# Rotary attention block: one of three channel tiles of a depthwise convolution on TensorE, and one block of outputs later in the loop

## The edit

The middle tile of the convolution moves from VectorE to TensorE: for each tap four matmuls with 64x64 diagonal weights, one for each quadrant of the array, add up in two further PSUM banks (`C`); ScalarE adds the bias and copies them into `CV`. The ring has five banks instead of six. VectorE keeps the first tile's taps for the odd images and the third tile's for the even ones. The convolution's matmuls of a pair stand between the pieces of the following even image, those of the last pair behind the last image. The second matmul of an output projection takes its lines from the new layout. In `attend_rot` the last product of a unit moves behind the first group of transposes of the next.

```diff
--- before.py
+++ after.py
@@ -1607,7 +1607,7 @@
 
 def prepare_rot(nc, sems, name, x_in, stream_out, w, gavg, part_rows, v_rows):
 
-    RING, BLOCKS = 6, 3
+    RING, BLOCKS = 5, 3
     PIECES = 2 * GROUPS
     TILES_N = 3
     N_TAPS = TAPS * TAPS
@@ -1636,12 +1636,11 @@
         return AT[n] % RING
 
 
-    HEAD_TAPS = N_TAPS // 2 + 1
-    TAPS_ODD = [(0, k) if a == 0 else (1, k) for k in range(N_TAPS) for a in range(2) if a == 0 or k < HEAD_TAPS]
-    TAPS_EVEN = [(2, k) if a == 0 else (1, HEAD_TAPS + k) for k in range(N_TAPS) for a in range(2)
-                 if a == 0 or HEAD_TAPS + k < N_TAPS]
+    TAPS_ODD = [(0, k) for k in range(N_TAPS)]
+    TAPS_EVEN = [(2, k) for k in range(N_TAPS)]
     TAP_AT = {n: i for i, n in enumerate(TAPS_ODD + TAPS_EVEN)}
-    PAIR_TAPS = TILES_N * N_TAPS
+    PAIR_TAPS = 2 * N_TAPS
+    GRID = ((0, 0), (1, 1), (0, 1), (1, 0))
 
     with ExitStack() as ctx:
         def sb(n, shape, dt=F32):
@@ -1651,6 +1650,7 @@
             return sems.enter_context(nc.semaphore(f"{name}_{n}"))
 
         T = ctx.enter_context(nc.psum_tensor(f"{name}_T", [P, RING, BANK], F32))
+        C = ctx.enter_context(nc.psum_tensor(f"{name}_C", [P, 2, BANK], F32))
         mean_ps = ctx.enter_context(nc.psum_tensor(f"{name}_mean", [P, BANK], F32))
         X = sb("X", [HALF, 2, 2, TOKENS])
         XN = sb("XN", [HALF, 2, 2, TOKENS])
@@ -1676,6 +1676,9 @@
         one_line = sb("one_line", [1, P])
         lw = sb("lw", [P, TILES_N, N_TAPS])
         lb = sb("lb", [P, TILES_N])
+        lw_mid = sb("lw_mid", [P, N_TAPS, 64])
+        lb_mid = sb("lb_mid", [P, 2])
+        wo_mid = sb("wo_mid", [P, 2, CHANNELS])
         wo = sb("wo", [P, TILES_N, CHANNELS])
         bo = sb("bo", [HALF, 2])
         gavg_sb = sb("gavg", [HALF, HALF])
@@ -1705,10 +1708,13 @@
         v_stored = [sem(f"v{s}_stored") for s in range(2)]
         taps = sem("taps")
         y_stored = sem("y_stored")
+        convolved = sem("convolved")
+        conv_kept = sem("conv_kept")
         pool_set = sem("pool_set")
         out_of = {"act": t_act, "dve": t_dve}
         const = ((cos, "cos"), (sin, "sin"), (sign, "sign"), (bqk, "bqk_all"), (bqkr, "bqkr_all"), (wv, "wv_all"),
-                 (bv, "bv_tiles"), (bv_line, "bv_line"), (lw, "lw_tiles"), (lb, "lb_tiles"), (wo, "wo_tiles"), (bo, "bo"))
+                 (bv, "bv_tiles"), (bv_line, "bv_line"), (lw, "lw_tiles"), (lb, "lb_tiles"), (wo, "wo_tiles"), (bo, "bo"),
+                 (lw_mid, "lw_mid"), (lb_mid, "lb_mid"), (wo_mid, "wo_mid"))
         CONSTS = 16 * (len(const) + 2 * GROUPS)
         SETUP = 2
 
@@ -1848,12 +1854,30 @@
                 free(n)
                 if odd == 0 and m == 0 and t == 0:
                     pe.wait_ge(taps, PAIR_TAPS * (p + 1))
+                    pe.wait_ge(conv_kept, 2 * (p + 1))
                 alone(pe)
-                for k, (j, lines) in enumerate(((1, slice(64, P)), (2, slice(0, P))) if odd else
-                                               ((0, slice(0, P)), (1, slice(0, 64)))):
-                    last = nc.tensor.matmul(T[0:HALF, slot(n)], wo[lines, j, m * HALF:(m + 1) * HALF],
-                                            CV[lines, p % 2, j, t * BANK:(t + 1) * BANK], start=k == 0, stop=k == 1)
+                nc.tensor.matmul(T[0:HALF, slot(n)], wo[:, 2 * odd, m * HALF:(m + 1) * HALF],
+                                 CV[:, p % 2, 2 * odd, t * BANK:(t + 1) * BANK], start=True, stop=False)
+                lines = slice(64 * t, 64 * t + 64)
+                last = nc.tensor.matmul(T[0:HALF, slot(n)], wo_mid[lines, odd, m * HALF:(m + 1) * HALF],
+                                        CV[lines, p % 2, 1, odd * BANK:(odd + 1) * BANK], start=False, stop=True)
                 last.then_inc(t_ready, 1)
+
+            def convolve(p, first, count):
+
+                if first == 0:
+                    pe.wait_ge(t_act, TALLY[("vc", p, 1, 1)])
+                    need(pe, conv_kept, 2 * p)
+                alone(pe)
+                for k in range(first, first + count):
+                    dy, dx = divmod(k, TAPS)
+                    for i, t in GRID:
+                        lines, y = slice(64 * i, 64 * i + 64), dy + 16 * t
+                        last = nc.tensor.matmul(C[64 * t:64 * t + 64, i], lw_mid[lines, k],
+                                                VP[lines, p % 2, 1, y:y + 16, dx:dx + SIDE],
+                                                start=k == 0, stop=k == N_TAPS - 1)
+                if first + count == N_TAPS:
+                    last.then_inc(convolved, 1)
 
             def outputs(p):
                 for odd in range(2):
@@ -1875,12 +1899,16 @@
                     for h in range(2):
                         for what in ("qk", "qkr"):
                             rotated(what, b, g, h)
+                        if b and not odd:
+                            first = N_TAPS * (2 * g + h) // PIECES
+                            convolve(p - 1, first, N_TAPS * (2 * g + h + 1) // PIECES - first)
                     if g == 1 and b + 1 < IMAGES:
                         mean(b + 1)
                 for j in range(4):
                     values(b, j)
                 if odd and p:
                     outputs(p - 1)
+            convolve(IMAGES // 2 - 1, 0, N_TAPS)
             outputs(IMAGES // 2 - 1)
 
 
@@ -2007,6 +2035,7 @@
                 act.wait_ge(t_ready, AT[n] + 1)
                 if t == 0:
                     need(act, taps, PAIR_TAPS * (p - 1))
+                    need(act, convolved, p - 1)
                 alone(act)
                 nc.scalar.activation(VP[:, p % 2, j, 2 + 16 * t:18 + 16 * t, 2:2 + SIDE],
                                      T[:, slot(n)].rearrange("p (y x) -> p y x", x=SIDE),
@@ -2020,6 +2049,15 @@
                 alone(act)
                 nc.scalar.copy(VT[:, b % 2, 2 * j:2 * j + 2, :, 0:DIM],
                                T[:, slot(n), 0:2 * CHANNELS].rearrange("p (c h d) -> p c h d", c=2, d=DIM)).then_inc(t_act, 1)
+
+            def keep(p):
+                act.wait_ge(convolved, p + 1)
+                if p > 1:
+                    act.wait_ge(t_ready, AT[("oc", 2 * p - 3, 1, 1)] + 1)
+                alone(act)
+                for i in range(2):
+                    nc.scalar.activation(CV[:, p % 2, 1, i * BANK:(i + 1) * BANK], C[:, i], ACT.Identity,
+                                         bias=lb_mid[:, i:i + 1]).then_inc(conv_kept, 1)
 
             def outputs(b):
                 for m in range(2):
@@ -2039,11 +2077,14 @@
                         padded(p, j, t)
                 for i in range(PIECES):
                     high(PIECES * b + i)
+                if b and not odd:
+                    keep(p - 1)
                 for j in range(4):
                     values(b, j)
                 if odd and p:
                     outputs(b - 3)
                     outputs(b - 2)
+            keep(IMAGES // 2 - 1)
             outputs(IMAGES - 2)
             outputs(IMAGES - 1)
 
@@ -2268,10 +2309,10 @@
                     if not (isinstance(u, int) and u == UNITS - 1):
                         scores(u + 1, 1 - par, *SCORES[nth_pair], nth)
 
-                if not isinstance(u, int) or u:
-                    outputs(u - 1, 1 - par, CHUNKS - 1)
                 for kc in range(CHUNKS):
                     transposed(u, par, kc, 0)
+                    if kc == 0 and (not isinstance(u, int) or u):
+                        outputs(u - 1, 1 - par, CHUNKS - 1)
                     if kc == 6:
                         ahead(3)
                     transposed(u, par, kc, 1)
@@ -2556,6 +2597,12 @@
             a[p + "wo_tiles"], a[p + "bv_tiles"], a[p + "lb_tiles"] = (
                 t[by_tile] for t in (wo[3], bv, inp["L3_conv_lepe_b"]))
             a[p + "lw_tiles"] = inp["L3_conv_lepe_w"].reshape(TAPS * TAPS, CHANNELS).T[by_tile]
+            a[p + "lw_mid"] = np.zeros((2, 64, TAPS * TAPS, 64), f)
+            for c in range(64):
+                a[p + "lw_mid"][:, c, :, c] = a[p + "lw_tiles"][:, 1].reshape(2, 64, -1)[:, c]
+            a[p + "lw_mid"] = a[p + "lw_mid"].reshape(P, TAPS * TAPS, 64)
+            a[p + "lb_mid"] = np.tile(a[p + "lb_tiles"][:, 1].reshape(2, 64).T, (2, 1))
+            a[p + "wo_mid"] = np.tile(a[p + "wo_tiles"][:, 1].reshape(2, 64, CHANNELS).transpose(1, 0, 2), (2, 1, 1))
             for n in ("sin", "cos"):
                 a[p + n] = np.tile(inp[f"L3_conv_{n}"].reshape(TOKENS, DIM).T, (P // DIM, 1))
             a[p + "sign"] = np.where(np.arange(P) % 2, 1.0, -1.0).astype(f)[:, None]
```

## What the kernel has to compute

```python
def _L3_conv_ref(x, sin, cos, mask, wq, bq, wk, bk, wv, bv, lepe_w, lepe_b, wo, bo):
    ...
    v = x @ wv.T + bv
    lepe = jax.lax.conv_general_dilated(v, lepe_w, window_strides=(1, 1), padding=[(2, 2), (2, 2)],
        dimension_numbers=('NHWC', 'HWIO', 'NHWC'), feature_group_count=C) + lepe_b
    ...
    qk = jnp.einsum('bnld,bnmd->bnlm', qr, kr) + mask
    attn = jax.nn.softmax(qk, axis=-1)
    out = jnp.einsum('bnlm,bnmd->bnld', attn, vr)
    out = jnp.swapaxes(out, 1, 2).reshape(B, H, W, -1) + lepe
    return out @ wo.T + bo
...
x = x + _L3_conv_ref(_gn(x), ...)
```

## Baseline

| what | us |
|---|---|
| median of 3 runs | 7292.68 (7282.69 to 7308.12) |
| profiled execution | 7301.99 |
| its span in the trace | 7300.2 |
| TensorE busy (share) | 6517.9 (89%) |
| VectorE busy | 5206.6 (71%) |
| ScalarE busy | 3826.8 (52%) |
| GpSimd busy | 669.6 (9%) |

### One profiled run, no edit

The page is one execution under the profiler, slowest core; times in us unless marked ns, Lnnn a source line. Parts: engine busy times, 40 slices in busy tenths (PEclk is TensorE's granted clock), DMA queues, the critical chain, the costliest instruction groups (busy, mean ns, idle before and its releaser), DMA issues. The chain is left out here.

```text
span 7300.2 us, 137293 instructions
## 1 busy us (share of the span) xinstructions
PE 6517.9 (89%) x48448; PEld 3947.0 (54%) x48448; DVE 5206.6 (71%) x7539; ACT 3826.8 (52%) x6953; POOL 669.6 (9%) x775
## 2 busy tenths in 40 slices
PE   3999999999977999389999999996775999999999
PEld 2666665666454555255665656653332555555555
DVE  4766667666665788467767676665886788888887
ACT  0455555555522677135555555551111788888887
POOL 0011110110020000001111111101110000000000
PEclk8999999999987999689999999997776999999999
DMA  6766676766469998586676766643223556555564
GB/s 173 176 143 150 136 152 144 149 143 130 79 195 214 165 145 127 145 189 146 143 150 142 154 145 141 145 84 106 88 76 88 125 143 143 131 142 138 130 149 96
DMA packets 505045, 1014.50 MB, mean 139 GB/s; under 512 B 81607, under 2 KB 278024, under 8 KB 458808
## 3 DMA queue, kind: packets, MB, share of 16 engines
q1 hardware_dynamic: 457206, 921.57, 54.9%
q0 software_dynamic: 47360, 86.53, 7.9%
HBM read 673.02 MB, written 358.93 MB: 141 GB/s over the span
## 5 line engine op out<-in xcount | busy, mean ns | idle before, releaser
L1563 ACT ACTIVATE a_PROB<-a_T 128x512 f32<-128x512 f32 x3072 | 1670.1, 596 | 1471.5 <-PE a_T L1270 1454.4
L1427 DVE TENSOR_REDUCE a_nmp<-a_S 128x2 f32<-128x1024 f32 x1536 | 1878.2, 1224 | 699.6 <-PE a_S L1291 687.0
L2311 DVE CUSTOM_DVE_ANT_0 a_X<-a_S,a_mask 128x1024 f32<-128x1024 f32 x768 | 909.8, 1222 | 276.3 <-PE a_S L2220 213.1
L2368 ACT ACTIVATE a_PROB<-a_T 128x512 f32<-128x512 f32 x1536 | 843.9, 596 | 244.3 <-PE a_T L2234 241.8
L1266 PE MATMUL a_T<-a_QW,a_KW 64*128 64x512 f32 x3072 | 769.5, 493 | 107.2 <-issue 69.2
L2234 PE MATMUL a_T<-a_ident,a_X 128*128 128x128 f32 x6144 | 856.6, 280 | 2.4 <-DVE a_X L2316 2.4
L1266 PEld LDWEIGHTS a_T<-a_QW,a_KW 64*128 64x128 f32 x3072 | 298.8, 184 | 1034.0 <-issue 1015.4
L2234 PEld LDWEIGHTS a_T<-a_ident,a_X 128*128 128x128 f32 x6144 | 664.5, 141 | 313.4 <-issue 301.2
L1304 PE MATMUL a_O<-a_PROB,a_V 128*32 128x512 f32 x6144 | 829.2, 611 | 0.5 <-ACT a_PROB L1563 0.5
L1285 PE MATMUL a_S<-a_KW,a_QW 64*128 64x512 f32 x3072 | 638.5, 404 | 59.1 <-DMA a_QW<-a_rel_rows 41.4
L1291 PEld LDWEIGHTS a_S<-a_KV,a_QV 64*128 64x128 f32 x6144 | 621.1, 190 | 112.2
(11 more groups left out here) (168 smaller groups left out, 7993.7 us busy)
## 6 DMA issues: line engine op xcount, KB each, us to landing
a_rel_rows<-a_RL SPq DMA_DIRECT2D x384, 256.0 KB, 2.4
a_QV<-a_part_rows SPq DMA_DIRECT2D x384, 256.0 KB, 7.6
a_K<-part_rows SPq DMA_DIRECT2D x576, 128.0 KB, 5.2
a_part_rows<-a_part SPq DMA_DIRECT2D x48, 1024.0 KB, 12.4
a_QV<-a_part_rows SPq DMA_DIRECT2D x384, 128.0 KB, 8.1
a_QV<-a_rel_rows SPq DMA_DIRECT2D x384, 128.0 KB, 10.5
a_QW<-a_rel_rows SPq DMA_DIRECT2D x192, 256.0 KB, 11.8
a_mask<-L_mask SPq DMA_DIRECT2D x48, 1024.0 KB, 7.5
```

Of the source, the lines that this page charges most:

```text
L1427: nc.vector.tensor_reduce(nmp[:, qh, c, 2 * pr:2 * pr + 2, kh], S[:, pr], AX.X, ALU.max).then_inc(s_done, 1)
L1563: nc.scalar.activation(PROB[:, s % PRING, 2 * pr + sd], T[:, slot((u, ("st", s, pr, sd)))], ACT.Exp).then_inc(t_act, 1)
L2311: nc.vector.tensor_tensor_reduce(out=X[:, v % 2, c, g], in0=S[:, sd].rearrange("p a b -> p (a b)"), in1=mask[:, n % 2, g, c], scale=1.0, s ...
L2368: nc.scalar.activation(PROB[:, kc % PRING, 2 * p:2 * p + 2].rearrange("p g x -> p (g x)"), T[:, slot(("t", kc, p))], ACT.Exp, scale=-1.0). ...
```

## A guess before measuring

VectorE was taken as the preparation's usual limit, TensorE close behind and co-limit of even images after the change; TensorE limits the rotary loop. 7,292.7 - 70 (preparation) - 33 (loop) = about 7,190 us, range 7,145 to 7,240.

## Measured

About level: a run takes 0.4% less time than it did.

The changed kernel takes 7264.84 us (median of 5 runs, 7262.58 to 7279.36) against 7298.5 us for the kernel before in the same series (7282.69 to 7308.12): ratio 0.996, 95% interval 0.9942 to 0.9977. It is faster, by 34 us and not by the 103 us forecast: about a third of the predicted microseconds came. The two profiled executions, from which all rows come, lie 22.7 us apart (spans of 7300.2 and 7277.5 us), so the rows can account for 23 us and not for all 34; the interval allows 17 to 42 us. The intervals given here use executions in the chip's fast state alone, which leaves out two in the series of the last two experiments, 13,907.5 us with six banks and 7516.6 us of the kernel before; a ratio need not be exactly the quotient of two medians.

What follows compares the result with a forecast made beforehand.

Steps and rivals of the forecast that it cites:

- Preparation about -70 us: Rotary preparation: sum of the taps moved, fewer final taps, dependent taps and more constants, about -70 us.
- half of VectorE's gain would be given back in the even images: Preparation: TensorE becomes co-limit of the even images, so half of VectorE's 140 us gain is lost.
- -15: After the preparation's last piece: 25 VectorE taps remain of 37, -15 us.
- +10: Preparation: VectorE's remaining taps each depend on the one before, perhaps +0.1 us each, +10 us.
- +3: Preparation: more constants cost about 3 us.
- 112 us off, not 140: Preparation: 100 of the 300 taps leave VectorE at 1.4 us each, 140 us.
- Three at once: Convolution on TensorE: 400 quadrant matmuls overlap three at once, about 140 us instead of 430, 35 us in the tail.
- the sum's 34 us: Preparation's end: the 34 us of final outputs stay.
- The loop: Rotary loop, TensorE-limited: the next unit's first transposes fill a 0.34 us wait in 96 units, -33 us.
- The other side: Preparation: quadrants do not overlap, TensorE gets 430 us against 140 us freed, kernel about 7,350 us; chance of slower 0.06.

Runs made afterwards that it cites:

- the last two experiments: The changed kernel with six ring banks, group means sharing the ring (7255.76 us); the changed kernel with 16 extra matmuls behind each odd-image piece (7272.51 us).

## Review

### Why the prediction was wrong

**Main cause.** 100 of 300 convolution taps left VectorE and 112 us of its work went, but its waits for TensorE grew by 110 us, and the preparation took 673.6 us instead of 671.1. At the end of every image TensorE has a row of work that VectorE's next piece has to wait out: the image's values and the next image's values, and behind images 3, 5 and 7 eight output projections between them. VectorE, 11 us quicker through each image, reached that row sooner and waited there: 36 us instead of 17 us where the projections stand, 10 to 15 us where it had hardly waited at the other ends. With the projections moved between the pieces of the odd image and everything else kept, the kernel took 7184.21 us, 73 us less than the changed kernel (each taken against its own series), and the wait of 36 us fell to 8 us. That shows that this row held the preparation.

**The row also became slower, and that was not foreseen.** Its work was left as it was, but the eight projections behind an odd image took 31.2 us instead of 23.2, all of them at half the TensorE clock; with the next values the row lost 10.7 us behind image 3 and 10.2 us behind image 5, and the projections alone 8.4 us behind image 7 and 6.6 us in the last row of all. That is some 36 us (an estimate, from one profiled execution of each kernel), half of what the preparation fell short by. All seven traces agree where the projections stand behind the odd image: 22.4 to 23.5 us in both runs with three tiles on VectorE, one of them with the smaller ring, and about 31.2 us in all five with the middle tile on TensorE and the projections in one row, also with six banks, with 23 of that tile's 25 taps left out, and with extra matmuls in front. What keeps the clock low is open; the last row of the kernel ran in 16.4 us in one execution and in 29.8 us in another of the same preparation.

**"Preparation about -70 us": failed.** With the new preparation and the old loop the kernel took 7292.45 us, 1.5 us over the kernel before (ratio 1.0, 0.9991 to 1.001). The step that failed is that half of VectorE's gain would be given back in the even images, to the convolution on TensorE, and the rest kept. In the even image 4 all but 0.5 us of it was given back (69.5 us became 69.0), image 6 became 1 us longer, and the odd images 3 and 5, which were to keep theirs, became 4.9 and 4.4 us longer (86.9 to 91.8 and 87.2 to 91.6). Nor was it mainly the convolution that took it: with 23 of the 25 taps left out on TensorE a pair of images became only 3.5 us shorter, 157.1 us instead of 160.6, and it was 156.7 us before the change. The gain was lost at the images' ends, to work counted as old and so as harmless. The 65.0 us that VectorE already waited for products were known, but not where they were: 6.3, 21.9, 17.3 and 17.6 us before images 0, 1, 4 and 6. A wait that is there already swallows whatever its engine saves just ahead of it.

**How the sum was made.** Its terms, -70, -15, +10 and +3, give -72. The 12 taps fewer behind the last piece are also among the 100 of the first term and so count twice, and 0.1 us more on each of 200 remaining taps is 20 us and not 10.

**The smaller ring: missing from the sum.** One PSUM bank fewer in the kernel before costs 39 us (7329.72 us; 19 to 43 us by the interval). But with six banks in the changed kernel (7255.76 us, ratio 0.996) no gain clear of the noise of some 15 us is left, and the wait before image 4 is the same 36 us. So it does not add to the main cause.

**VectorE's work: 112 us off, not 140.** By busy time a tap took 1.357 us before (390.7 us for 288) and 1.468 us after (281.8 us for 192), 0.11 us more. In the row behind the last image, 24 taps took 31.66 us (1.32 us from start to start) and before 36 taps 44.63 us (1.24 us): there it is 0.08 us for depending on the tap just ahead, near the 0.1 us of the estimate.

**The quadrants: better than reckoned.** Three at once were assumed. A tap's four 64x64 matmuls overlap almost fully: 32 records, 16 matmuls of 512 columns, took from 5273.41 to 5277.05 us, 3.64 us at the full clock, or 0.91 us for four, where one matmul of 512 columns takes 0.86 us. The Trainium skill says in "TensorEngine Tiling (Array Packing)", Key Properties, that "Different tiles can execute LdWeights and Matmul in parallel", and this trace agrees. The whole convolution kept TensorE busy 92.8 us and not 140.

**The tail: -15 us expected, +11 us found.** From the last piece's start to the loop's first transposes it was 124.8 us before (5547.4 to 5672.2) and 135.8 us after (5536.9 to 5672.7). VectorE's taps there ended 26 us sooner, but TensorE had 31.2 us of projections, 23.3 us of convolution and 29.8 us of projections again, almost in a row, and so became the limit. The convolution ran at the full clock, the projections mostly at half; the last ones, reckoned as unchanged (the sum's 34 us was the length of the window they stood in), had taken 23.2 us.

**The loop: right in mechanism, 23 us and not 33.** The last product of a unit was to fill a wait of 0.34 us in each of 96 units, and the wait went. Splitting the eight records of transposes into two groups cost 0.13 us of it, and the unit fell from 16.83 to 16.59 us, 23 us in all. This was the only gain that the traces show. By the medians the loop's new order is worth 35 us (7264.84 against 7292.45 us, each against its own series), with an uncertainty of some 15 us.

**The other side.** Quadrants that don't overlap were named as the way to a slower kernel; they overlap. The range of 7,145 to 7,240 us missed because it varied the overlap and not the point that mattered. That the kernel came out faster at all is due to the loop.

### What to carry to other kernels

Before giving an engine less work, find where it already waits and for whom: work saved ahead of such a wait only lengthens it. When work moves to another engine, look at the rows of that engine's program in which it does nothing that the first one needs; such a row belongs between pieces where it idles, not behind the last. Work that a change leaves alone can still take another time afterwards: here the same projections took 31.2 us instead of 23.2, so look at the clock they ran at before and after. A bank or buffer given up has a price of its own, to be measured alone, but it need not add to the other costs.

### What the runs showed of the hardware

TensorE's clock fell to 1.2 GHz in work without a gap. In the run with extra matmuls it was busy all the time from 5,150 to 5,240 us (50.00 and 40.00 us, granted clock 1.00 and 0.53), the values' matmuls took 0.92 us a group up to 5199.99 us and 1.61 us at 5201.35 us, and sixteen projection matmuls followed at 1.95 us each. The same projections, two output tiles at a time between other matmuls, mostly ran at 1.0 us each in the run that spread them. In the kernel before they took 23.2 us in one row, and the clock was full again before their end. The Trainium skill states in "TensorE: Matmul & The Clock Gate", Part 1, that the default state is throttled and activity releases it; here activity alone did not hold the full clock, and the measurement decides. What does is open: mixing the projections with other work and shortening the stretch went together in the run that spread them.

Four matmuls in four 64x64 quadrants, each of 512 fp32 columns, took 0.91 us together at the full clock, against 0.86 us for one matmul of 512 columns.
